# One inverse root a unit for both passes, its scratch in the scores' bank, four slots of rotated rows and a new order of work

**Profiler page.** How to read it: one execution, slowest core, us unless ns; L and a number is a source line. 1 busy time by engine, 2 the same in 40 slices (tenths; PEclk the granted TensorE clock), 3 DMA queues, 4 the chain that set the end, 5 groups by cost and what they waited for, 6 DMA issues and landing times.

```text
span 485.4 us, 14593 instructions; the slowest of 8 cores (482.9 to 485.4 us)
## 1 busy us (share of the span) xinstructions
PE 448.8 (92%) x5158; PEld 367.6 (76%) x5158; DVE 432.7 (89%) x1238; ACT 399.4 (82%) x775; POOL 327.5 (67%) x299
## 2 busy tenths in 40 slices
PE   9847779999999999999999999999999999999975
PEld 7735668788788778778788778778878877878873
DVE  3789999999999999999999999999999999999744
ACT  3626769989899889999989999989899888888851
POOL 5467786885886875877876867867868775576300
PEclk9989999999999999999999999999999999999988
DMA  6632100271100360100351100450110410110100
GB/s 179 171 100 77 45 18 19 61 215 33 46 18 18 84 194 29 48 18 18 108 172 28 47 22 13 127 168 14 46 34 2 131 35 1 46 34 3 51 7 12
DMA packets 20403, 30.21 MB, mean 62 GB/s; under 512 B 2158, under 2 KB 12396, under 8 KB 19692
## 3 DMA queue, kind: packets, MB, share of 16 engines
q1 hardware_dynamic: 19532, 27.70, 19.5%
q10 hardware_dynamic: 800, 1.57, 1.2%
HBM read 18.00 MB, written 0.26 MB: 38 GB/s over the span
## 4 chain that ended last, share of the span: by engine, by line
PE 32%; DVE 29%; POOL 17%; issue 13%; ACT 6%; DMA 1%; DVEq 1%; SPq 0%; POOLq 0%; ACTq 0%
POOL rotated L1149 10%; POOL rotated L1137 6%; PE bank L451 5%; PE bank L421 5%; PE bank L380 4%; DVE turned L710 4%; DVE ssq L715 4%; DVE rotated L698 3%; PE bank L402 3%; PE bank L381 3%; PE bank L387 3%; DVE total L768 3%; ACT squares L968 2%; PE bank L433 2%; DVE hid L795 2%
## 5 line engine op out<-in xcount | busy, mean ns | idle before, releaser
L1149 POOL TENSOR_TENSOR rotated<-rotated,root_y 128x512 f32<-128x512 f32 x96 | 99.3, 1045 | 105.5 <-DVE root_y L612 101.7
L1137 POOL TENSOR_TENSOR rotated<-rotated,turned 128x512 f32<-128x512 f32 x96 | 123.1, 1283 | 0.7 <-DVE rotated L698 0.2
L968 ACT ACTIVATE squares<-bank 128x512 f32<-128x512 f32 x96 | 56.7, 594 | 26.9 <-PE bank L387 26.8
L380 PE MATMUL bank<-w_lo,xs_hi 128*128 128x512 f32 x144 | 65.9, 457 | 6.5 <-DVE rotated L698 5.6
L402 PE MATMUL bank<-ident,rotated 128*128 128x128 f32 x384 | 59.4, 280 | 10.0 <-POOL rotated L1149 9.9
L698 DVE TENSOR_TENSOR rotated<-bank,tab 128x512 f32<-128x512 f32 x96 | 65.6, 683 | 1.4 <-ACT squares L968 0.5
L890 ACT ACTIVATE pt<-bank 64x512 f32<-64x512 f32 x96 | 56.9, 592 | 11.2 <-PE bank L433 8.9
L710 DVE TENSOR_TENSOR turned<-bank,tab 128x512 f32<-128x512 f32 x96 | 63.3, 680 | 1.0 <-issue 0.5
L715 DVE TENSOR_REDUCE ssq<-squares 128x8 f32<-128x512 f32 x96 | 62.9, 676 | 0.0
L402 PEld LDWEIGHTS bank<-ident,rotated 128*128 128x128 f32 x384 | 42.9, 141 | 25.8 <-POOL rotated L1149 22.8
L451 PEld LDWEIGHTS bank<-pt,vring 128*64 128x64 f32 x1536 | 51.0, 137 | 14.2 <-issue 11.8
(11 more groups left out here) (116 smaller groups left out, 876.0 us busy)
## 6 DMA issues: line engine op xcount, KB each, us to landing
vring<-vring SPq DMA_DIRECT2D x48, 192.0 KB, 2.5
raw<-in_wqkv SPq DMA_DIRECT2D x5, 1536.0 KB, 8.6
wo<-in_wo SPq DMA_DIRECT2D x6, 512.0 KB, 6.2
w<-in_w SPq DMA_DIRECT2D x6, 341.0 KB
raw<-in_wqkv ACTq DMA_DIRECT2D x2, 768.0 KB, 9.1
vring<-vring SPq DMA_DIRECT2D x24, 64.0 KB, 2.3
qks<-in_qks SPq DMA_DIRECT2D x6, 128.0 KB, 3.3
w<-in_w SPq DMA_DIRECT2D x6, 128.0 KB
```

What stands on the lines that cost most here:

```text
L380: mm(dst[:], xh, w_lo[:, buf, cols], start=True, stop=False)
L1137: gp.tensor_tensor(x, x, turned[:, n % 2, s, :], ALU.add).then_inc((W.add_q, W.add_k)[s], 1)
L1149: gp.tensor_tensor(x, x, root_y[:, n % 2, HPC * s:HPC * s + HPC].unsqueeze(2).to_broadcast([128, HPC, DH]), ALU.mult).then_inc((W.norm_q, ...
```

**Timings so far.**

| | before |
|---|---|
| time, median of 3 runs | 487.18 us (486.76 to 488.27) |
| span of the profiled execution, slowest core | 485.4 us |
| spans of the 8 cores | 482.9 to 485.4 us |
| PE busy | 448.8 us (92%) |
| DVE busy | 432.7 us (89%) |
| ACT busy | 399.4 us (82%) |
| POOL busy | 327.5 us (67%) |

**Computes.**

```python
def attn_layer(x, Wqkv, qs, ksc, Wo):
    q, k, v = jnp.split(x @ Wqkv, 3, -1)
    q, k, v = (sh(q), sh(k), sh(v))                  # 16 heads of 64
    q = l2norm(q) * qs
    k = l2norm(k) * ksc
    q = q * cos * scale + rotate_half(q) * sin * scale
    k = k * cos * inv + rotate_half(k) * sin * inv
    out = local_attention(q, k, v)                   # windows of 32, each sees itself and the one before
    return out.transpose(0, 2, 1, 3).reshape(b, n, INNER) @ Wo

def ffn_layer(x, g, bln, W1, b1, W2, b2):
    xn = (x - mu) / jnp.sqrt(var + 1e-05) * g + bln
    a, gate = jnp.split(xn @ W1 + b1, 2, -1)
    return a * jax.nn.gelu(gate, approximate=False) @ W2 + b2

x = x + attention(layernorm(x))                      # a small causal attention, once
for i in range(6):
    x = attn_layer(shift_tokens(x), ...) + x
    x = ffn_layer(shift_tokens(x), ...) + x
```

**Modification.** One `root` a unit takes the 32 sums of squares of both passes and the variance column: 33 columns and ten steps, where there were two roots of 16 and 17 columns and nine steps. The scaled input and two of the scratch tiles lie in the scores' bank `p_s`, and each of the steps 2 to 9 reads one operand in PSUM and one in SBUF. The bank's next mask waits for the root, and the root waits until the scores before it have been read. The mask is written by two matmuls of 64 rows each, not by one of 128. `rotated` has four slots where it had two. The list of work of every engine is new: query and key copies, attention adds and `ffn_out` are cut into parts, and the reciprocal of the softmax stands apart from its sum.

VectorE's turn is now, with the age of the unit in brackets: softmax_inverse(2u) [2], root steps 0 to 1 [1], gate 1 [4], root steps 2 to 4 [1], gate 2 [4], root steps 5 to 9 [1], add_ffn [4], rotate_cos of queries 2u+1 [1], softmax_top 2u+1 [2], split_rows [0], softmax_centre 2u+1 [2], rotate_sin of queries 2u+1 [1], normalise [3], softmax_total and softmax_inverse 2u+1 [2], the rotations and norms of pass 2u and the keys' rotations of pass 2u+1 [0], softmax_top and softmax_centre 2u [1], norms of keys 2u+1 [0], softmax_total 2u [1], add_attention [2], norms of queries 2u+1 [0], gate 0 [3], variance [2].

TensorE's turn is now: probs_transposed 2u [2], ffn_out part 2 [4], mask and scores 2u+1 [2], attend 2u [2], keys 2u [0], rows_back [3], values 2u and transposes of keys 2u [1], queries 2u [0], transposes of queries 2u [1], out_projection 0 [2], keys 2u+1 [0] with the transposes of keys 2u+1 [1] between, values 2u+1 [1] with probs_transposed 2u+1 [2] between, mask and scores 2u [1], attend 2u+1 [2], queries 2u+1 [0], out_projection 1 [2], hidden 0 and 1 [3], centred_rows [2], transposes of queries 2u+1 [1], hidden 2 and ffn_out parts 0 and 1 [3].

The core of the diff:

```diff
+STEPS = 10
+
+VLAG = 2
+
+ROOTS_BEFORE = (1, 2)
+CENTRED_BEFORE = -1
+
...
-        rotated = sb("rotated", [128, 2, 2, COLS])
+        rotated = sb("rotated", [128, RING_V, 2, COLS])
...
-        ssq = sb("ssq", [128, 2, 2 * HPC + 1])
-        root_y = sb("root_y", [128, 2, 2 * HPC + 1])
-        root_t = sb("root_t", [128, 2, 2 * HPC + 1])
+        ssq = sb("ssq", [128, 2, CPU * 2 * HPC + 1])
+        root_y = sb("root_y", [128, 2, CPU * 2 * HPC + 1])
+        root_t = sb("root_t", [128, 2, CPU * 2 * HPC + 1])
+        root_c = sb("root_c", [128, 2, CPU * 2 * HPC + 1])
...
+            def mask(n):
+
+                wait(pe, W.centred, n)
+                wait(pe, W.root_step, STEPS * min(n // CPU + ROOTS_BEFORE[n % CPU], UNITS + VLAG))
+                for p in range(2):
+                    mm(p_s[64 * p:64 * p + 64, :], ident_b[:, 64 * p:64 * p + 64], wmask[:, n // CPU % TPB, :],
+                       start=True, stop=False, skip_group_check=True)
...
-                wait(pe, W.centred, n)
-                mm(p_s[:], ident_b[:], wmask[:, t, :], start=True, stop=False, skip_group_check=True)
...
-                wait(dve, W.qt_done if s == 0 else W.kt_done, n - 1)
+                wait(dve, W.qt_done if s == 0 else W.kt_done, n - RING_V + 1)
...
-                v.tensor_reduce(ssq[:, n % 2, HPC * s:HPC * s + HPC],
+                u, h = divmod(n, CPU)
+                first = HPC * (2 * h + s)
+                v.tensor_reduce(ssq[:, u % 2, first:first + HPC],
                                 squares[:, n % 2, s, :].rearrange("p (h d) -> p h d", h=HPC), AX.X, ALU.add
                                 ).then_inc((W.ssq_q, W.ssq_k)[s], 1)
 
-            def root(n, first, last):
-
-                u, h = divmod(n, CPU)
-                w = u - 2 if h == 1 and u >= 2 else None
-                cols = slice(0, 2 * HPC + (1 if w is not None else 0))
-                s, y, t = ssq[:, h, cols], root_y[:, h, cols], root_t[:, h, cols]
+            def split_root(s, y, a, b, c, k):
+
+                if k == 1:
+                    return v.tensor_scalar(y.bitcast(I32), s.bitcast(I32), -0.5, MAGIC, ALU.mult, ALU.add)
+                if k == 2:
+                    return v.scalar_tensor_tensor(a, y, -0.5, s, ALU.mult, ALU.mult)
+                if k == 5:
+                    return v.tensor_tensor(a, y, s, ALU.mult)
+                if k in (3, 6):
+                    return v.tensor_tensor(b, a, y, ALU.mult)
+                if k == 7:
+                    return v.tensor_tensor(c, a, y, ALU.mult)
+                if k == 4:
+                    return v.scalar_tensor_tensor(y, b, 1.5, y, ALU.add, ALU.mult)
+                return v.scalar_tensor_tensor(b, b, -10.0 / 3.0, c, ALU.add, ALU.mult)
+
+            def root(u, first, last):
+
+                w = u - VLAG if u >= VLAG else None
+                width = CPU * 2 * HPC + (1 if w is not None else 0)
+                s, a, b = (p_s[:, 64 * k:64 * k + width] for k in range(3))
+                y, c, out_y = (one[:, u % 2, 0:width] for one in (root_t, root_c, root_y))
                 for k in range(first, last):
-                    wait(dve, root_step[h], ROOT * u + k)
+                    wait(dve, W.root_step, STEPS * u + k - (k == 7))
                     if k == 0:
-                        heads = ssq[:, h, 0:2 * HPC]
-                        if n < CLOCKS:
-                            wait(dve, W.ssq_q, n + 1)
-                            wait(dve, W.ssq_k, n + 1)
-                            ins = v.tensor_scalar(heads, heads, 1e-24, ROOT_SCALE, ALU.max, ALU.mult)
-                        else:
-                            ins = v.tensor_scalar(heads, heads, 1e-24, None, ALU.max)
+                        wait(dve, W.centred, min(CPU * u + CENTRED_BEFORE, CLOCKS))
+                        wait(dve, W.ssq_q, min(CPU * u + CPU, CLOCKS))
+                        wait(dve, W.ssq_k, min(CPU * u + CPU, CLOCKS))
+                        if w is not None:
+                            wait(dve, W.var_in, w + 1)
+                        ins = v.tensor_scalar(s, ssq[:, u % 2, 0:width], 1e-24, ROOT_SCALE, ALU.max, ALU.mult)
+                    elif k == STEPS - 1:
+                        if w is not None:
+                            wait(dve, W.xn_ready, w - 1)
+                        wait(dve, W.norm_q, min(CPU * (u - 1), CLOCKS))
+                        wait(dve, W.norm_k, min(CPU * (u - 1), CLOCKS))
+                        ins = v.scalar_tensor_tensor(out_y, b, 5.0, y, ALU.add, ALU.mult)
                     else:
-                        if k == 1:
-                            if w is not None:
-                                wait(dve, W.var_in, w + 1)
-                                wait(dve, W.xn_ready, w)
-                            wait(dve, W.norm_q, min(n - 1, CLOCKS))
-                            wait(dve, W.norm_k, min(n - 1, CLOCKS))
-                        ins = inverse_root(s, y, t, k)
-                    ins.then_inc(root_step[h], 1)
+                        ins = split_root(s, y, a, b, c, k)
+                    ins.then_inc(W.root_step, 1)
 
             def variance(u):
 
                 wait(dve, W.fsq_ready, u + 1)
-                v.tensor_scalar(ssq[:, 1, 2 * HPC:2 * HPC + 1], f_var[:, u % 2, :], ROOT_SCALE / D, ROOT_SCALE * LN_EPS,
+                last = CPU * 2 * HPC
+                v.tensor_scalar(ssq[:, (u + VLAG) % 2, last:last + 1], f_var[:, u % 2, :], 1.0 / D, LN_EPS,
                                 ALU.mult, ALU.add).then_inc(W.var_in, 1)
...
-                wait(pool, root_step[n % CPU], ROOT * (n // CPU + 1))
+                u, h = divmod(n, CPU)
+                first = HPC * (2 * h + s)
+                wait(pool, W.root_step, STEPS * (u + 1))
                 wait(pool, (W.add_q, W.add_k)[s], n + 1)
-                x = rotated[:, n % 2, s, :].rearrange("p (h d) -> p h d", h=HPC)
-                gp.tensor_tensor(x, x, root_y[:, n % 2, HPC * s:HPC * s + HPC].unsqueeze(2).to_broadcast(
+                x = rotated[:, n % RING_V, s, :].rearrange("p (h d) -> p h d", h=HPC)
+                gp.tensor_tensor(x, x, root_y[:, u % 2, first:first + HPC].unsqueeze(2).to_broadcast(
```

More of the change, by code:

```diff
@@ L233, in shifted, with half @@
             return src[:, b, TILE * t:TILE * t + TILE]
[L235 to L239, removed]
+        def half(e, first, width):
+            return slice(64 * e, 64 * e + 64), slice(first + e, first + e + width)
         @block.sync
@@ L499, in hidden, with ffn_out @@
                 ins.then_inc(w1_done[c], 1)
[L501 to L510, removed]
+            def ffn_out(u, c):
+                w = FCH[c]
+                if c == 0:
+                    wait(pe, W.v_out, turns["v"])
+                    wait(pe, W.x_next, 2 * turns["out"])
+                    turns["out"] += 1
+                wait(pe, gate_done[c], u + 1)
+                ins = mm(p_v[:, 0:TILE], w2[0:w, (u // NT) % 2, c, :], hid[0:w, c, :],
+                         start=(c == 0), stop=(c == len(FCH) - 1))
+                if c == len(FCH) - 1:
+                    ins.then_inc(W.w2_done, 1)
             def finish(w):
@@ L520, in finish @@
                 wait(pe, W.fin_add, k)
-                for half, (rows, cols) in enumerate(halves(b, TILE * t, TILE)):
-                    wait(pe, W.fin_tr, 2 * k + half)
-                    first = 128 * k + 64 * half
+                for e in range(2):
+                    rows, cols = half(e, TILE * t, TILE)
+                    wait(pe, W.fin_tr, 2 * k + e)
+                    first = 128 * k + 64 * e
                     transpose(p_q[:, first:first + 64], X[rows, b, cols], ident[rows, rows]).then_inc(W.fin_tr, 1)
-            for i in range(UNITS + 12):
-                for u in at(i, 7):
+            first_rows(1)
@@ L528, in _ @@
+            for i in range(UNITS + 41):
+                for u in at(i, 2):
                     probs_transposed(CPU * u)
[L529 to L534, removed]
+                for u in at(i, 4):
+                    ffn_out(u, 2)
+                for u in at(i, 2):
+                    mask(CPU * u + 1)
+                    scores(CPU * u + 1)
+                    attend(CPU * u)
+                for u in at(i, 0):
+                    project_high(CPU * u, 1)
+                    project_low(CPU * u, 1)
+                for u in at(i, 3):
+                    rows_back(u)
+                for u in at(i, 1):
@@ L535, in _ @@
                     project_high(CPU * u, 2)
                     project_low(CPU * u, 2)
-                    transposes(CPU * u, 0)
-                for u in at(i, 7):
-                    attend(CPU * u)
-                for u in at(i, 6):
+                    transposes(CPU * u, 1)
+                for u in at(i, 0):
+                    project_high(CPU * u, 0)
+                    project_low(CPU * u, 0)
+                for u in at(i, 1):
+                    transposes(CPU * u, 0)
+                for u in at(i, 2):
```

(227 more changed lines are left out.)

142 lines of the change are left out of this document (38 added, 104 removed).

**Effect.** Run time went up by 0.57%.

| | before | changed |
|---|---|---|
| time, median (lowest to highest) | 487.4 us (486.72 to 488.27), 6 runs | 490.25 us (488.45 to 514.55), 6 runs |
| ratio changed to before, 95% interval | | 1.0057 (1.0029 to 1.0085) |
| span of the profiled execution, slowest core | 485.4 us | 487.0 us |
| DVE busy | 432.7 us | 414.4 us |
| PE busy | 448.8 us | 441.1 us |

The kernel became 0.6% slower, although VectorE has 18 us less to do.

A forecast was written before the change was run, and what follows sets the result against it. VectorE was taken to set the 17.87 us period, TensorE and ScalarE close behind; of 1.1 to 1.6 us a unit saved there, 0.45 us was to arrive, times 24 units 11 us less: 476 us, between 466 and 488.

The forecast's parts named there:

- VectorE sets the period: Steady part: VectorE, busy 16.9 us of a 17.87 us unit, sets the period, with TensorE (17.4) and ScalarE (16.4) close behind.
- the sum: Whole kernel: 24 units at 0.45 us less each make 11 us less, 476 us.
- the strongest way to end slower: Root's scratch in scores' bank: next mask waits for ten steps, TensorE stalls about 0.5 us net a unit, 498 us; slower 0.22.
- The gain a unit: Steady part: the period falls from 17.87 to about 17.4 us, 0.45 us a unit.
- The size of the root: VectorE's joint root: ten steps of 0.18 to 0.23 us, 2.1 to 2.6 us a unit, against about 3.7 before.
- The second mask matmul: TensorE, each pass: one more mask matmul adds up to 0.4 us a pass if the two do not overlap.
- How far TensorE can be packed: TensorE, each unit: its 17.4 us busy time counts overlapping starts; guessed packable to about 17 us, not further.
- the first two steps: VectorE's root: its first two steps lose their slow cases, 228 and 233 ns on average.

**Why the prediction was wrong.**

The forecast was 476 us: VectorE sets the period of 17.9 us a unit, one joint root takes 1.1 to 1.6 us a unit off it, TensorE and ScalarE let 0.45 us of that through, and 24 units make 11 us. Measured were 490.25 us against 487.4 us before, slower by 0.6%.

**The main cause.** Two losses outweigh what the steady part gained, and taking away either turns the result into a gain. The larger is TensorE's wait: the root's scratch sits in the scores' bank, so the mask waits until all ten steps are done. With the scratch in unused columns of another bank and that wait gone the kernel took 482.19 us, 8.1 us less; with the scratch there and the wait kept, 489.23 us. The other loss is at the two ends. In the profiled executions the time to the end of the first unit grew by 4.3 us and what follows the last unit by 2.9 us, while the 20 units between gained 4.6 us. With the second batch's first rows moved behind the first projections the kernel took 486.19 us; with the last four tiles finished one by one, 486.89 us; with both, 484.19 us, 6.1 us less. With all three edits it took 477.34 us.

**The step that failed** is the sum. It took 24 times 0.45 us off and added nothing, where two terms were due. The first is the mask's wait for the joint root. The prediction named it as the strongest way to end slower, with 0.22 for slower in all, and put it at nothing in the sum; it costs 0.4 us a unit on average (17.70 us with it, 17.29 us without). It stands in the code, and in the lists of work the root's last step is due only shortly ahead of the mask. The second is the fill and the drain, which the prediction did not look at, though the diff moves work in both: the transposes of the second batch's first rows go ahead of the loop, where TensorE waits 4.20 us for a norm, and the output's last steps behind all units, in four rounds of 1.19 us. Neither touches the root, and neither shows in a steady unit. Taken away one at a time these two terms measured 8.1 and 6.1 us, taken away together 12.9 us, of the 14 us between forecast and result.

**The gain a unit was half of the forecast.** 0.45 us were forecast, 0.23 us came (17.93 to 17.70 us), and 0.64 us with the wait gone (17.29 us). The size of the root was right: 1.4 us less work a unit, with steps of 184 to 200 ns. But VectorE's whole busy time a unit fell by 0.6 us only (16.9 to 16.3 us, scaled from 240 to 300 us), as the subtraction that splits the rows became longer. The cost of the wait isn't even either. Of the 8.4 us that it adds to 20 units, 6.4 us fall in seven of them, where that subtraction took 1.07 to 1.15 us, and 1.9 us in the other thirteen.

**That VectorE set the period wasn't shown.** The forecast rests on it. In the chain that ended last before the change, TensorE had 32% of the span, VectorE 29% and GpSimd 17%; after the change 57%, 17% and 3%. GpSimd's multiplications by the root stood idle behind the root for 101.7 us in the kernel before; in the changed kernel all their idle time is 4.2 us. So the steady gain can come from less work on VectorE, or from the four slots and the new order, which took GpSimd off the chain. No run changed one of them alone, and this stays open.

**The second mask matmul cost nothing that shows.** Up to 0.4 us a pass was feared if the two don't overlap. On the chain the pair took 0.34 us where the one took 0.21 us, but the 32 score matmuls behind it took 0.93 us where they took 1.08 us: 1.27 against 1.29 us in all. How far TensorE can be packed, put at 17 us by a guess, no run tested. The 477.34 us with all three edits are near the forecast, but that is another kernel and doesn't make the forecast right.

**What to carry to other kernels.**

A change of order has three prices: a unit in the steady part, the fill and the drain. Take the time of one event a unit (first, last and one in between) before and after; here the fill and drain cost 7.2 us against 4.6 us gained. Scratch borrowed from a buffer that another engine is about to write turns a latency nobody waited for into one on the chain; look for unused columns of a buffer whose other users don't wait for it. Here that move was worth more (8.1 us) than both ends.

**What the runs showed of the hardware.**

**Two SBUF inputs against GpSimd.** The subtraction that splits a tile's rows (`xs_lo`, 128 columns, both inputs in SBUF) took 0.28 us in the steady part before. In the changed kernel it was 0.38 us in most units and 1.07 to 1.15 us in seven of them:

```profile
L695 DVE TENSOR_TENSOR xs_lo<-X,xs_hi x24: 279/382/1146, 24.9 to 428.9; 128x128 fp32r<-128x128 f32 x24
```

The rows of one slow case, VectorE's and GpSimd's timeline of the changed kernel:

```profile
251.54 1.15 DVE L695 TENSOR_TENSOR xs_lo<-X,xs_hi 128x128 fp32r<-128x128 f32 x1
```

```profile
249.49 3.05 POOL L1197 TENSOR_TENSOR rotated<-rotated,root_y 128x512 f32<-128x512 f32 x3
```

GpSimd's three multiplications of about 1.02 us end at 252.54 us, the subtraction at 252.69 us: it ran over the whole of the third. The Trainium skill, "SBUF — State Buffer", section "Who interferes with whom", says that a VectorE instruction with two SBUF inputs contends with a GpSimd instruction that reads SBUF, and that the shared ports are an exclusive lock. The trace agrees, 1.15 us against 0.28 us in the kernel before, where GpSimd stood idle beside it (254.45 us). The durations between fit as well. With the scratch in the other bank and no wait, the subtraction mostly took 0.62 us:

```profile
231.25 0.62 DVE L694 TENSOR_TENSOR xs_lo<-X,xs_hi 128x128 fp32r<-128x128 f32 x1
```

```profile
230.44 1.28 POOL L1155 TENSOR_TENSOR w_lo<-raw,w_hi 128x512 fp32r<-128x512 f32 x1
```

GpSimd's instruction ends at 231.72 us, the subtraction at 231.87 us. In the changed kernel's ordinary case of 0.38 us (234.06 to 234.44 us) GpSimd's ends at 234.30 us. Each time the subtraction ends 0.14 to 0.15 us after the GpSimd instruction that was running when it began, so its length depends on where in that instruction it begins.

The turns show what this costs. In the changed kernel the seven turns with the long subtraction took 18.05 to 18.07 us, the other thirteen of the 20 took 17.44 to 17.72 us; in these seven TensorE's weight loads stood idle for 4.4 us behind the subtraction. Without the mask's wait the same seven turns had it at 0.38 or 0.39 us and took 17.13 to 17.17 us; with the scratch in the other bank and the wait kept it was 1.13 to 1.15 us again. So most of what the wait costs, 6.4 of 8.4 us, comes where it moves the subtraction onto a GpSimd multiplication. No run kept the wait and took this collision away, so the two aren't separated by an experiment.

**PSUM operands cost the small steps little.** A root step on 33 columns with one operand in PSUM took 184 to 200 ns, seven of the nine steps on 16 or 17 columns, wholly in SBUF, 175 to 176 ns. The other two, on average 228 and 233 ns, had medians of 180 and 175 ns and single cases up to 520 and 1221 ns; in the changed kernel the first two steps never took more than 196 ns.

**The clock at the ends.** From 28 to 44 us the changed kernel's TensorE had the lower of its two levels, 1.2 GHz (granted clock 0.50), after standing idle from 23.9 to 28.07 us:

```profile
24.00:28.00 4.00, 0.00 (x0) 0.00 (x0) 2.84 (x15) 0.59 (x3) 1.28 (x2) 0.90 0.01 2
28.00:32.00 4.00, 3.22 (x8) 2.14 (x8) 1.19 (x2) 1.96 (x4) 2.51 (x2) 0.50 0.00 0
...
36.00:40.00 4.00, 2.81 (x6) 1.70 (x6) 3.69 (x14) 1.42 (x3) 3.17 (x3) 0.50 0.36 154
```

The Trainium skill, "TensorE: Matmul & The Clock Gate", section "What's actually happening", calls the lower level the default that activity releases. The fall behind the idle stretch agrees with that; that the clock stayed at 0.50 until 44 us, with TensorE busy for 2.81 to 3.65 of every 4 us, isn't explained by any run here. With the first rows moved behind the first projections it was 0.50 to 0.53 from 28 to 40 us too, then rose to 0.76, and unit 0 ended 5 us earlier. In the drain the clock differs between executions: from 450 to 475 us it was 1.00 in the changed kernel's profile and 0.80 with only the last tiles' finish moved, and units 20 to 23 took 35.6 and 39.3 us. Such differences of 1 to 4 us between single executions are why medians of whole runs decide here, and single profiles only say where the time went.
